# Reordering the instruction lists of VectorE, ScalarE and TensorE in a ternary-weight feed-forward kernel

### What does this kernel compute?

```python
w = weights[subjects]; b = bias[subjects]
y = jnp.einsum('bct,bcd->bdt', x, w) + b[:, :, None]      # 64x64 per item, T = 512

def _ternary_weight(w, group_size):                       # groups of 64 along the last axis
    wb = w.astype(jnp.bfloat16)
    wg = wb.reshape(-1, group_size)
    scale = jnp.clip(jnp.mean(jnp.abs(wg), axis=-1, keepdims=True), 1e-08, None)
    q = jnp.clip(jnp.round(wg / scale), -1.0, 1.0)
    return (q * scale).reshape(w.shape)

w1 = _ternary_weight(W_fc, 64)                            # 2048 x 512
h = jnp.square(jax.nn.relu(jnp.einsum('bsd,hd->bsh', y, w1)))
hn = h * jax.lax.rsqrt(jnp.mean(jnp.square(h), axis=-1, keepdims=True) + eps)
w2 = _ternary_weight(W_proj, 64)                          # 512 x 2048
out = x + jnp.einsum('bsh,dh->bsd', hn, w2)
```

### What does the change do?

The same instructions are issued in new orders on the three engines, and TensorE issues two idle matmuls less (of the five behind `first_product(1, 0)`, three are left). No instruction's operands, shape or waits are changed.

```diff
@@ scalar
             digit(0)
-
             y_high(0)
+            digit(1)
             y_high(1)
-            digit(1)
-
             digit(2)
-
+            widen(2)
             digit(3)
-
-            widen(2)
             digit(4)
-
             widen(3)
             relu(0)
             digit(5)
-
+            high(0)
             square(0)
             digit(6)
-
-            high(0)
             widen(5)
+            relu(1)
             digit(7)
-
-            relu(1)
+            high(1)
             digit(8)
-
             widen(7)
             square(1)
             digit(9)
-
-            high(1)
+            relu(2)
+            square(2)
             widen(9)
-            relu(2)
             digit(10)
-
-            square(2)
             high(2)
+            fourth(0)
             widen(10)
             digit(11)
-
-            fourth(0)
             fourth(1)
             widen(11)
             relu(3)
             square(3)
             digit(12)
-
             high(3)
             widen(12)
@@ vector
             half(0)
+            absolute(1)
             shift(0)
-            absolute(1)
             difference(0)
-
             half(1)
             shift(1)
+            difference(1)
+            absolute(2)
             scale_direct(0)
-            difference(1)
-
-            absolute(2)
             y_low(0)
             half(2)
+            absolute(3)
+            shift(2)
             y_low(1)
-            absolute(3)
+            difference(2)
+            absolute(4)
+            half(3)
             scale_direct(1)
-            half(3)
-            shift(2)
-            absolute(4)
-            difference(2)
-
+            scale(2)
             shift(3)
             half(4)
             difference(3)
-
+            shift(4)
             absolute(5)
-            scale(2)
-            shift(4)
+            difference(4)
+            absolute(6)
+            scale(3)
             half(5)
-            absolute(6)
-            difference(4)
-
-            scale(3)
             shift(5)
             absolute(7)
+            difference(5)
             half(6)
-            difference(5)
-
+            scale_direct(4)
+            shift(6)
             absolute(8)
-            shift(6)
+            difference(6)
             half(7)
-            scale_direct(4)
-            difference(6)
-
+            scale(5)
             absolute(9)
-            scale(5)
+            half(8)
             shift(7)
-            half(8)
             difference(7)
-
+            scale_direct(6)
             shift(8)
-            scale_direct(6)
+            difference(8)
+            half(9)
+            shift(9)
+            scale(7)
             absolute(10)
-            difference(8)
-
-            half(9)
-            scale(7)
-            shift(9)
+            difference(9)
+            scale_direct(8)
+            half(10)
             absolute(11)
-            difference(9)
-
-            half(10)
-            scale_direct(8)
+            scale(9)
+            scale_direct(9)
             shift(10)
-            scale(9)
+            difference(10)
             low(0)
-            difference(10)
-
-            low(1)
             absolute(12)
             half(11)
-            scale_direct(9)
+            shift(11)
             scale(10)
-            shift(11)
             difference(11)
-
+            low(1)
             half(12)
+            scale_direct(10)
             scale(11)
-            scale_direct(10)
             low(2)
+            scale_direct(11)
             shift(12)
             difference(12)
-
             fold(0)
-            scale_direct(11)
+            fold(1)
             scale(12)
-            fold(1)
             low(3)
             scale_direct(12)
@@ tensor
             first_product(1, 0)
+            first_product(2, 0)
             idle(2)
             means(5)
-            idle(3)
+            first_product(2, 1)
+            idle(1)
             means(6)
-            first_product(2, 0)
-            first_product(2, 1)
+            first_product(3, 0)
             means(7)
-            first_product(3, 0)
             first_product(3, 1)
...
             first_product(6, 0)
+            first_product(6, 1)
             means(10)
-            first_product(6, 1)
             first_product(7, 0)
             first_product(7, 1)
+            first_product(8, 0)
             means(11)
-            first_product(8, 0)
+            first_product(8, 1)
+            squares(2, 1, first=True)
+            squares(2, 3)
+            squares(2, 0)
+            squares(2, 2)
             projection(9, 0)
             projection(9, 1)
-            first_product(8, 1)
             projection(9, 2)
-            squares(2, 3, first=True)
+            means(12)
             projection(9, 3)
-            means(12)
             projection(10, 0)
-            squares(2, 1)
             projection(10, 1)
             projection(10, 2)
-            squares(2, 2)
             projection(10, 3)
-            squares(2, 0)
             projection(11, 0)
             projection(11, 1)
+            squares(3, 1)
             projection(11, 2)
+            squares(3, 3)
+            projection(11, 3)
+            squares(3, 2)
             squares(3, 0)
-            squares(3, 2)
-            projection(11, 3)
-            squares(3, 3)
-            squares(3, 1)
             fourths(last=True)
             last_projection(12)
```

More of the change, by code:

```diff
@@ L518, in _ @@
             shift(1)
-            scale_direct(0)
             difference(1)
             absolute(2)
+            scale_direct(0)
             y_low(0)
             half(2)
+            absolute(3)
+            shift(2)
             y_low(1)
-            absolute(3)
+            difference(2)
+            absolute(4)
+            half(3)
             scale_direct(1)
-            half(3)
-            shift(2)
-            absolute(4)
-            difference(2)
+            scale(2)
             shift(3)
@@ L535, in _ @@
             difference(3)
+            shift(4)
             absolute(5)
-            scale(2)
-            shift(4)
+            difference(4)
+            absolute(6)
+            scale(3)
             half(5)
-            absolute(6)
-            difference(4)
-            scale(3)
             shift(5)
             absolute(7)
+            difference(5)
             half(6)
-            difference(5)
+            scale_direct(4)
+            shift(6)
             absolute(8)
-            shift(6)
+            difference(6)
             half(7)
-            scale_direct(4)
-            difference(6)
+            scale(5)
             absolute(9)
-            scale(5)
+            half(8)
             shift(7)
-            half(8)
             difference(7)
+            scale_direct(6)
             shift(8)
-            scale_direct(6)
-            absolute(10)
             difference(8)
             half(9)
+            shift(9)
             scale(7)
-            shift(9)
+            absolute(10)
+            difference(9)
+            scale_direct(8)
+            half(10)
             absolute(11)
-            difference(9)
-            half(10)
-            scale_direct(8)
+            scale(9)
+            scale_direct(9)
             shift(10)
-            scale(9)
+            difference(10)
             low(0)
-            difference(10)
-            low(1)
             absolute(12)
             half(11)
-            scale_direct(9)
+            shift(11)
             scale(10)
-            shift(11)
             difference(11)
+            low(1)
             half(12)
+            scale_direct(10)
             scale(11)
-            scale_direct(10)
             low(2)
+            scale_direct(11)
             shift(12)
```

### Where does the old version spend its time?

How to read it: one execution, slowest core, us unless ns; L and a number is a source line. 1 busy time by engine, 2 the same in 40 slices (tenths; PEclk the granted TensorE clock), 3 DMA queues, 4 the chain that set the end, 5 groups by cost and what they waited for, 6 DMA issues and landing times.

```text
span 62.9 us, 938 instructions; the slowest of 8 cores (61.9 to 62.9 us)
## 1 busy us (share of the span) xinstructions
PE 53.2 (85%) x323; PEld 41.1 (65%) x326; DVE 50.8 (81%) x100; ACT 43.6 (69%) x49; POOL 9.6 (15%) x23
## 2 busy tenths in 40 slices
PE   2996799779989999689999929999999994999800
PEld 0331685338639999479798728975888883898400
DVE  4489688999999994999999999997499409995530
ACT  5638307600897999996999999999999998600000
POOL 3999970000000000000000000000005000003100
PEclk9999999999999999999999999999999999999997
DMA  0899999999999999999800000000000960000053
GB/s 0 227 200 126 182 126 145 173 159 155 176 184 158 177 167 161 187 161 174 148 18 0 0 0 10 0 0 0 5 0 0 206 128 0 0 0 0 0 195 138
DMA packets 2740, 6.12 MB, mean 97 GB/s; under 512 B 304, under 2 KB 560, under 8 KB 2736
## 3 DMA queue, kind: packets, MB, share of 16 engines
q0 software_dynamic: 2016, 4.72, 48.1%
q1 hardware_dynamic: 720, 1.35, 7.2%
HBM read 9.21 MB, written 0.52 MB: 155 GB/s over the span
## 4 chain that ended last, share of the span: by engine, by line
DMA 36%; ACT 15%; issue 15%; DVE 10%; PE 10%; POOL 8%; POOLq 0%; DVEq 0%; ACTq 0%
DMA w_raw<-w_all 29%; POOL w_raw L270 8%; DMA h<-h 7%; PE acc_ps L694 6%; DVE w_tern L437 4%; ACT h L313 3%; ACT h L324 3%; ACT w_tern L292 3%; ACT wt L299 2%; PE acc_ps L680 2%; ACT z_relu L306 2%; ACT h_hi L328 2%; PE gram_ps L653 1%; DVE wt L444 1%; DVE w_diff L429 1%
## 5 line engine op out<-in xcount | busy, mean ns | idle before, releaser
L292 ACT ACTIVATE w_tern<-w_diff 128x1024 int16<-128x1024 bf16 (+2 forms) x13 | 16.3, 1251 | 7.1 <-DVE w_diff L429 7.0
L643 PE MATMUL z_ps<-y_hi,wt 128*128 128x256 f32 x64 | 16.6, 297 | 0.0
L643 PE MATMUL z_ps<-y_lo,wt 128*128 128x256 f32 x64 | 15.7, 282 | 0.0
L643 PEld LDWEIGHTS z_ps<-y_hi,wt 128*128 128x128 f32 x64 | 12.2, 190 | 0.4
L643 PEld LDWEIGHTS z_ps<-y_lo,wt 128*128 128x128 f32 x64 | 12.2, 191 | 0.1
L680 PE MATMUL acc_ps<-wt,h_hi 128*128 128x512 f32 x24 | 10.0, 416 | 2.0 <-ACT wt L299 1.2
L627 PE MATMUL mean_ps<-w_abs,block_mean 128*128 128x256 bf16 (+2 forms) x50 | 8.7, 296 | 2.5 <-DVE w_abs L407 1.4
L429 DVE TENSOR_TENSOR w_diff<-w_raw,w_off 128x1024 int16<-128x1024 int16 (+2 forms) x13 | 10.5, 807 | 0.1
L299 ACT CAST wt<-w_tern 128x1024 fp32r<-128x1024 bf16 (+1 forms) x8 | 9.6, 1202 | 0.9 <-DVE w_tern L437 0.7
L680 PE MATMUL acc_ps<-wt,h_lo 128*128 128x512 f32 x24 | 9.4, 392 | 0.0
L702 PE MATMUL acc_ps<-warm 128*128 128x512 bf16 x25 | 7.8, 446 | 1.3 <-DVE warm L464 1.2
(11 more groups left out here) (57 smaller groups left out, 61.9 us busy)
## 6 DMA issues: line engine op xcount, KB each, us to landing
w_raw<-w_all POOLq DMA_DIRECT2D x4, 512.0 KB, 21.3
w_raw<-w_all POOLq DMA_DIRECT2D x7, 256.0 KB, 11.1
x_sb<-x SPq DMA_DIRECT2D x2, 256.0 KB, 4.9
h<-h POOLq DMA_DIRECT2D x1, 512.0 KB, 4.5
out<-x_sb SPq DMA_DIRECT2D x2, 256.0 KB, 2.2
small_sb<-small SPq DMA_DIRECT2D x1, 291.0 KB, 2.8
w_raw<-w_all POOLq DMA_DIRECT2D x2, 128.0 KB, 5.9
```

The costliest lines, as they stand in the source:

```text
L292: nc.scalar.activation(part(w_tern, c).bitcast(I16), part(w_diff, c).bitcast(BF16), ACT.Tanh, scale=DIGIT_SCALE).then_inc(digit_ready, 1)
L643: mm = nc.tensor.matmul(z_ps[:, q % 2, j * ROWS:(j + 1) * ROWS], fc_stationary(q, j, t), y[:, t, :], start=(t == 0 and y is y_hi), stop=(t ...
```

### How long did it take before?

| what | us |
|---|---|
| median of 3 runs | 65.49 (65.35 to 65.55) |
| span of the profiled execution, slowest core | 62.9 (cores 61.9 to 62.9) |
| busy TensorE matmul | 53.2 |
| busy VectorE | 50.8 |
| busy ScalarE | 43.6 |
| busy GpSimd | 9.6 |
| `digit` on ScalarE, 13 times | 16.3 |
| `widen` on ScalarE, 8 times | 9.6 |
| `difference` on VectorE, 13 times | 10.5 |
| `scale_direct` on VectorE, 9 times | 8.3 |
| `low` on VectorE, 4 times | 4.9, 1.22 each |

### What happened to the run time?

Faster: a run takes 3.3% less time than it did.

| | before | after |
|---|---|---|
| median time, us (runs) | 65.52 (4) | 63.16 (4) |
| range of the times, us | 65.35 to 66.02 | 62.83 to 63.22 |
| ratio, 95% interval | | 0.967 (0.963 to 0.972) |
| span of the profiled execution, slowest core, us | 62.9 | 61.3 |
| TensorE matmul, VectorE, ScalarE busy, share of span | 85%, 81%, 69% | 88%, 83%, 71% |

What follows compares the result with a forecast made beforehand. The prediction took ScalarE's fixed list, up to the second `fourth` and the accumulating DMA behind it, as the bound. DMA start 1.6 us sooner plus 0.6 us made 2.2 us, cut to 1.5 us: 64.0 us, range 63.2 to 65.1 us.

Steps and rivals of the forecast that it cites:

- the second `fourth` on ScalarE comes sooner: ScalarE's list up to the second `fourth`: fewer waits there let the accumulating DMA start 1.6 us sooner.
- the sum: Whole kernel: 0.7 and 0.9 us from ScalarE's waits start the DMA 1.6 us sooner; `scale_direct(11)` adds 0.6 us, together 2.2 us.
- `scale_direct(11)` moved ahead of the wait for the DMA: VectorE's tail: `scale_direct(11)`, issued before the wait for the accumulating DMA, saves another 0.6 us.
- `difference(2)` comes 1.3 us sooner: Early VectorE list: `difference(2)` runs some 1.3 us earlier; about half is lost at `widen(2)`, leaving 0.7 us.
- Two later waits of ScalarE vanish: ScalarE's waits of 0.41 and 0.50 us should mostly vanish, with `high` and `relu` moved ahead of digits: 0.9 us.
- TensorE's work moved into its wait of 1.19 us ahead of the first projection: TensorE before the first projection: `first_product(8, 1)` and quarter 2's squares fill its 1.19 us wait, so it can follow.
- Of 2.2 us, 0.7 us turn into new waits: Whole kernel: `scale` and `widen` follow their digits more closely with few buffers, so 1.5 us of 2.2 us is taken.
- The strongest way to a slower kernel: `widen(9)` behind 2 us of ScalarE work, TensorE's filler used early: projections later, some 65.9 us; chance of slower 0.09.

### Why was the prediction right on the direction and short on the size?

The kernel got faster by 2.36 us in the medians (65.52 to 63.16 us) and by 2.1 us by the ratio of 0.967; forecast were 1.5 us less and 64.0 us, with a range of 63.2 to 65.1 us, so the result lies at the range's lower end. **The main cause:** TensorE lost its waits in the second half of the kernel, and it now works without a break from about 32 us to its last matmul at 58 us. From a mark both orders share (the first matmul of `first_product(7, 0)`) to TensorE's last matmul it took 26.70 us before, 1.47 us of them idle, and 25.45 us after, with no idle time; it reached the mark 0.7 us sooner after VectorE's first instruction on the weights. The sum of the two, 2.0 us, agrees with the ratio. With the second halves of the three lists alone reordered, TensorE's waits behind the mark were gone as well and the kernel took 1.9% less. Which moves gave the 0.7 us ahead of the mark isn't shown.

- *The steps on which the forecast stood: the second `fourth` on ScalarE comes sooner, and so does the DMA that VectorE waits for.* True of the kernel before, and sooner it came: counted from VectorE's first `absolute`, the second `fourth` ended at 37.4 us where it had ended at 38.7 us (medians over cores), 1.3 us sooner and not the 1.6 us of the sum. With VectorE's wait for the DMA taken out (the DMA turned round, and a quarter's fourth powers left out of the norm) the kernel before took 1.7% less (1.1 us). In the changed kernel this is no longer what ends last: with the same wait taken out it kept its ratio of 0.967 to the kernel before. The last `low`, at the end of this path, came 1.8 us sooner and the last projection 2.0 us; the two ends now lie 0.1 us apart. So both paths had to shorten.
- *`scale_direct(11)` moved ahead of the wait for the DMA: 0.6 us.* Right. This and `fold(1)` moved alone, in the kernel before, took 1.2% off (0.8 us; 0.5 to 1.0 us by the interval). VectorE's idle time ahead of the fold went from 2.6 to 2.0 us, and TensorE's wait of 0.86 us for that instruction's output gave way to one of 0.22 us for the last `low`. VectorE takes its list strictly in turn: the inputs of `scale_direct(11)` were there, and it stood behind an instruction that waited. That is how the Trainium skill has it ("TensorE: Matmul & The Clock Gate", section "Architectural detail"), which calls ScalarE and VectorE strict first-in first-out; the 2.58 us ahead of the fold with such work ready behind it agree.
- *`difference(2)` comes 1.3 us sooner, and half of that is lost again to `widen(2)`.* Right, and near in size: counted from the first `absolute`, `digit(2)` starts 1.6 us sooner (8.3 to 6.7 us) and `digit(4)` 1.1 us sooner (11.8 to 10.7 us), 0.4 us of which is the wait of 0.41 us that vanished; `widen(2)` waits 0.81 us.
- *Two later waits of ScalarE vanish: 0.9 us.* Too large. The one of 0.41 us stood on every core, the one of 0.50 us on two of eight only; it was read from the slowest core, which had waited 0.81 us for the weights of chunk 9.
- *Each of these gains reaches the end, as the sum has it.* Not by itself: alone the gains of the first half are worth nothing. With only the first halves of the three lists reordered the ratio was 1.003 (0.999 to 1.007): TensorE reached the mark 0.5 us sooner and then waited 0.66 us longer, since ScalarE's `widen(9)` waited 1.02 us for VectorE.
- *TensorE's work moved into its wait of 1.19 us ahead of the first projection; it "can follow".* The mechanism was right (on six of the eight cores the wait was 0.6 to 0.7 us), but it was priced as a condition only, at nothing. It is what the gain needs. With TensorE's second half alone put back in the changed kernel it waited 1.8 us at that point, for the first `low`, and 1.0 us or more for an `absolute` some 7 us earlier, and the kernel took 2.6% more than before the change. Of these 1.7 us the granted clock makes 1.5 us: it fell to 1.2 GHz on five of the eight cores behind this wait. On the cores that kept 2.4 GHz the end came 0.1 to 0.3 us later than before the change: without TensorE's new order in the second half the new orders of VectorE and ScalarE bring nothing.
- *Of 2.2 us, 0.7 us turn into new waits: 1.5 us.* This step failed. The raw sum of 2.2 us was near the measured 2.1 to 2.4 us, and the discount had no row behind it. The new waits did not come: the only new one on ScalarE is the 0.81 us at `widen(2)`, which the sum had already counted; the one at `widen(12)` was there before and went from 0.7 to 0.4 us; and TensorE had none in its second half. That the raw sum fits so well is in part luck: ScalarE gave 1.3 us where 1.6 us were put down, and that TensorE's path shortened by nearly the same amount as the path through the DMA was not worked out.
- *The strongest way to a slower kernel: the projections start later because `widen(9)` stands behind `relu(2)` and `square(2)`.* They do start later: 30.5 us behind the first `absolute` in the median, where it was 28.9 us. It costs nothing, since TensorE does the last first product and the four `squares` of quarter 2 (1.8 us) in that time, and doesn't have to do them later. With TensorE's old order in the second half the danger was real, as said above.

The halves don't add. The first halves of the lists alone gave nothing, the second halves alone 1.9%, both together 3.3%. A gain in front counts here only once TensorE has no wait behind it that swallows it. The Trainium skill, "Perfetto Trace Analysis", section "Optimization Strategy", advises finding the gaps on the engine to be kept busy and what releases them; TensorE's idle time behind the mark (1.47 us before, none after, 2.13 us with the first halves alone) followed the outcome here. The chain of waits of the kernel before, which ran through ScalarE and the DMA, named 1.1 us of it.

Left open: what leaving out the two idle matmuls does by itself (they went together with the first halves, which gained nothing alone), and why the clock fell on some cores and not on others. Neither was tried.

### What carries over to other kernels?

When several engines share a tight pipeline, read the waits of the engine with the most work in a stretch first, and ask of every move whether such a wait ends sooner; a gain on another engine is worth only what that engine gets of it. Orders of several engines have to be changed together: work taken early on one needs filler on the next, and half of such a change can be worth nothing, or be a loss. A wait read from the slowest core alone may be that core's own: look at the others before it goes into a sum. An instruction that waits long should have nothing behind it in its list that another engine needs and that was ready.

### What did the runs show of the hardware that was not expected?

With TensorE's old second half in the changed kernel, a wait of TensorE of 1.8 us, some 6 us behind one of 1.0 to 1.2 us and with dense matmuls between and behind, was followed on five of eight cores by about 3 us at the lower granted clock (1.2 GHz), and on three by none, in one and the same execution. The lower clock does not need such a wait: with the second halves alone reordered one core had it from 12.3 to 15.7 us, where TensorE's longest wait since 8 us had been 0.54 us. In the profiled execution of the changed kernel all eight cores held the full granted clock while TensorE worked without a break for 26 us.
